# Two of four feed-forward projection chunks moved into the first attention, and half of the row gathers interleaved with the scatters

## The diff under test

The projection of chunks 0 and 1 is written into steps 12 to 17 of the first attention, with queries and keys in banks 6 and 7 and the transposed chunk and its values in bank 5. Their norm is computed by POOL, with an inverse root by three Newton steps in place of the root of ACT; POOL signals DVE, which makes the normed tiles in steps 12 and 14. POOL also makes the third bfloat16 part of chunk 0, which DVE made before. The barrier after the first attention becomes a mark that no engine waits at, twelve filler matmuls of PE in the projection stage go, and the load of B2R stands behind the stores of the parts. In both expert stages POOL issues 8 gathers, and then one gather ahead of each of the first 8 scatters.

```diff
+AHEAD = 8
...
+EARLY_PRE = 2
...
-                if step_ == NT - 2:
-                    pe.wait_ge(ld["b1"], 16)
-                    pe.transpose(bank[6][:, 0:E * FC], B1R, IDF[0:E * FC, 0:E * FC]).then_inc(s["b1_ps"], 1)
+                if step_ == 13:
+                    pe.wait_ge(s["v_ev"], NC)
+                    pre_turn(pe, s_pre, 0)
+                if step_ == 14:
+                    pe.wait_ge(s["q_ev"], NC)
+                    pe.wait_ge(s["k_ev"], NC)
+                    pe.wait_ge(prep["weights"], 1)
+                    pre_queries_keys(pe, s_pre, 0)
+                if step_ == 15:
+                    pe.wait_ge(ld["ffn"], 144)
+                    pre_values(pe, s_pre, 0)
+                if step_ == 16:
+                    pe.wait_ge(s_pre["v_ev"], 1)
+                    pre_turn(pe, s_pre, 1)
+                if step_ == 17:
+                    pe.wait_ge(s_pre["r2"], 2)
+                    pre_queries_keys(pe, s_pre, 1)
+            pre_values(pe, s_pre, 1)
+            pe.wait_ge(ld["b1"], 16)
+            pe.transpose(bank[0][:, 0:E * FC], B1R, IDF[0:E * FC, 0:E * FC]).then_inc(s["b1_ps"], 1)
 
...
                     at_least(act, s["o_ps"], t - 1)
                     act.activation(PT[:, (t % 2) * S:(t % 2) * S + w], bank[2 + t % 2][:, 0:w], ACT.Copy)\
                         .then_inc(s["pt"], 1)
+                t += 1
+                if t == 13:
+                    act.wait_ge(ld["small"], 36 * 16)
+                    pre_x_turned(act, s_pre, 0)
+                if t == 14:
+                    pre_first_part(act, s_pre, 0, 0)
+                    pre_first_part(act, s_pre, 0, 1)
+                if t == 15:
+                    second_part(act, s_pre, 0, 0)
+                if t == 16:
+                    second_part(act, s_pre, 0, 1)
+            act.activation(TABLE[:, 0:1], EPS[:, 0:1], ACT.Sqrt)
+            pre_x_turned(act, s_pre, 1)
             act.wait_ge(s["b1_ps"], 1)
-            act.activation(B1C[:, :], bank[6][:, 0:E * FC], ACT.Copy)
+            act.activation(B1C[:, :], bank[0][:, 0:E * FC], ACT.Copy)
 
...
                                              in1=tile_(X, t), op0=ALU.mult, op1=ALU.add).then_inc(s["done"], 1)
                     if t:
                         dve.wait_ge(s["done"], t)
-                        stats(dve, X, t - 1)
+                        last = stats(dve, X, t - 1)
+                        if t == 4 * EARLY_PRE:
+                            last.then_inc(prep["stats"], 1)
+                if step_ in (12, 14):
+                    dve.wait_ge(s_pre["std"], 1)
+                    ln_hat(dve, s_pre, X, True, 2 * step_ - 24, 2 * step_ - 20)
+                if step_ == 15:
+                    dve.wait_ge(ld["small"], 36 * 16)
+                    dve.wait_ge(ld["ffn"], 144)
+                    pre_rest(dve, s_pre, 0, 0)
+                if step_ == 16:
+                    pre_rest(dve, s_pre, 0, 1)
+                    pre_biased_values(dve, s_pre, 0)
...
                 store_parts(c)
+            if not merged:
+                sp.dma_start(B2R[:, :], bass.AP(a["b2"].tensor, 0, [[0, P], [1, E * P]])).then_inc(ld["moe"], 16)
             for b in range(SLOTS, batches):
...
+        def pre_banks(c):
+
+            return (6, 7, 5) if c < EARLY_PRE else (4 + c % 2, 6 + c % 2, c)
+
+        def pre_turn(pe, s, c):
+            pe.wait_ge(s["hat"], 4 * c + 4)
+            for i in range(4):
+                last = pe.transpose(bank[pre_banks(c)[2]][:, i * P:(i + 1) * P], hat_(4 * c + i), IDF[:, :])
+            last.then_inc(s["xt_ps"], 1)
+
+        def pre_queries_keys(pe, s, c):
+            q, k, _ = pre_banks(c)
+            pe.wait_ge(s["xt"], c + 1)
+            xc = XT[:, c * CH:(c + 1) * CH]
+            pe.matmul(bank[q][:, :], WQ[:, :], xc, start=True, stop=True).then_inc(s["q_ps"], 1)
+            pe.matmul(bank[k][:, :], WK[:, :], xc, start=True, stop=True).then_inc(s["k_ps"], 1)
+
+        def pre_values(pe, s, c):
+            for i in range(4):
+                last = pe.matmul(bank[pre_banks(c)[2]][:, i * P:(i + 1) * P], tile_(XT, 4 * c + i), WV[:, :],
+                                 start=True, stop=True)
+            last.then_inc(s["v_ps"], 1)
+
+        def pre_x_turned(act, s, c):
+            act.wait_ge(s["xt_ps"], c + 1)
+            act.activation(XT[:, c * CH:(c + 1) * CH], bank[pre_banks(c)[2]][:, :], ACT.Identity, scale=G1, bias=BE1)\
+                .then_inc(s["xt"], 1)
+
+        def pre_first_part(act, s, c, i):
+            act.wait_ge(s["k_ps" if i else "q_ps"], c + 1)
+            act.activation(part((QP, KP)[i], c, 0), halves(bank[pre_banks(c)[i]][:, :]), ACT.Identity, bias=(BQ, BK)[i])\
+                .then_inc(s["qa"], 1)
+
+        def pre_rest(dve, s, c, i):
+            dve.wait_ge(s["qa"], 2 * c + i + 1)
+            at_least(dve, s["q_done"], 2 * (c - 2) + i + 1)
+            dve.scalar_tensor_tensor(out=rest(c, i), in0=halves(bank[pre_banks(c)[i]][:, :]), scalar=(BQ, BK)[i],
+                                     in1=part((QP, KP)[i], c, 0), op0=ALU.add, op1=ALU.subtract).then_inc(s["r2"], 1)
+
+        def pre_biased_values(dve, s, c):
+            dve.wait_ge(s["v_ps"], c + 1)
+            dve.tensor_tensor(V[:, c * CH:(c + 1) * CH].rearrange("p (t n) -> p t n", n=P),
+                              bank[pre_banks(c)[2]][:, :].rearrange("p (t n) -> p t n", n=P),
+                              BVR[:, :].rearrange("p (o n) -> p o n", o=1).to_broadcast([P, 4, P]), ALU.add)\
+                .then_inc(s["v_ev"], 1)
+
...
         def ffn_pre_pe(pe, s):
-            for _ in range(DENSE):
-                pe.matmul(bank[7][:, :], IDB[64:P, :], KS[64:P, 0:CH], start=True, stop=True)
...
+            pre_turn(pe, s, 2)
+            pre_turn(pe, s, 3)
+            pe.wait_ge(s["r2"], 3)
+            pre_queries_keys(pe, s, 2)
+            pre_values(pe, s, 2)
+            pe.wait_ge(s["v_ev"], 2)
+            pe.wait_ge(s["r2"], 4)
+            pre_queries_keys(pe, s, 3)
+            pre_values(pe, s, 3)
             pe.wait_ge(s["r2"], 2 * NC)
             b_small_pe(pe)
 
...
         def ffn_pre_act(act, s):
-            ln_twice_act(act, s)
...
+            lo = 4 * EARLY_PRE
+            pre_first_part(act, s, 1, 0)
+            pre_first_part(act, s, 1, 1)
+            act.wait_ge(s["var"], 1)
+            act.activation(tok["c"][:, lo:], tok["var"][:, lo:], ACT.Sqrt, bias=EPS[:, 2:3], scale=1.0 + LN_EPS)\
+                .then_inc(s["std"], 1)
+            act.activation(tok["std"][:, lo:], tok["var"][:, lo:], ACT.Sqrt, bias=EPS[:, 0:1]).then_inc(s["std2"], 1)
+            second_part(act, s, 1, 0)
+            second_part(act, s, 1, 1)
+            for c in (2, 3):
+                pre_x_turned(act, s, c)
+            for c in (2, 3):
+                pre_first_part(act, s, c, 0)
+                pre_first_part(act, s, c, 1)
+            for c in (2, 3):
+                second_part(act, s, c, 0)
+                second_part(act, s, c, 1)
+
+        def ffn_pre_dve(dve, s):
+            lo = 4 * EARLY_PRE
+            ln_variance(dve, s, X, NT - 1, lo, NT)
+            pre_rest(dve, s, 1, 0)
+            pre_rest(dve, s, 1, 1)
+            dve.wait_ge(s["std"], 2)
+            dve_then(dve, dve.reciprocal(tok["rt"][:, lo:], tok["c"][:, lo:]))
+            ln_hat(dve, s, X, True, lo, lo + 4)
+            dve.wait_ge(s["std2"], 1)
+            dve_then(dve, dve.reciprocal(tok["rstd"][:, lo:], tok["std"][:, lo:]))
+            dve.tensor_tensor(tok["c"][:, lo:], tok["c"][:, lo:], tok["rstd"][:, lo:], ALU.mult).then_inc(s["rescaled"], 1)
+            ln_hat(dve, s, X, True, lo + 4, NT)
+            pre_biased_values(dve, s, 1)
+            b_small_repeat(dve)
+            for c in (2, 3):
+                pre_rest(dve, s, c, 0)
+                pre_rest(dve, s, c, 1)
+                pre_biased_values(dve, s, c)
             b_small_blocks(dve)
...
+
+        def early_norm(pool, done):
+            n = 4 * EARLY_PRE
+            st = ST[:, 0:6 * n].rearrange("p (t k) -> p t k", k=6)
+            me, ve, mo, vo = (st[:, :, i] for i in (1, 2, 4, 5))
+            ta, tb, mean, rt, c_ = (tok[x][:, 0:n] for x in ("a", "b", "mean", "rt", "c"))
+            v, y, h = ROOT[:, :], RINV[:, :], RTMP[:, :]
+            done(pool.tensor_tensor(ta, me, mo, ALU.subtract), 0)
+            done(pool.tensor_tensor(tb, ve, vo, ALU.add), 0)
+            done(pool.tensor_tensor(mean, me, mo, ALU.add))
+            done(pool.tensor_scalar(mean, mean, 0.5, None, ALU.mult), 0)
+            done(pool.tensor_tensor(ta, ta, ta, ALU.mult))
+            done(pool.tensor_scalar(ta, ta, float(P // 4), None, ALU.mult))
+            done(pool.tensor_tensor(ta, ta, tb, ALU.add))
+            done(pool.tensor_scalar(v[:, 0:n], ta, (1.0 + LN_EPS) / P, LN_EPS * LN_EPS, ALU.mult, ALU.add), 0)
+            done(pool.tensor_scalar(v[:, n:2 * n], ta, 1.0 / P, LN_EPS, ALU.mult, ALU.add))
```

(60 more changed lines are left out.)

## What the kernel has to compute

```python
x = x + attn_a(layernorm(x))
x = x + ffn(layernorm(x))
x = x + attn_b(layernorm(x))
x = x + ffn(layernorm(x))

def ffn(x):                                   # NH = 16 heads of 8, E = 8 experts
    hn = layernorm(x, ln1_g, ln1_b)
    q, k, v = (heads(hn @ w + b) for w, b in ((wq, bq), (wk, bk), (wv, bv)))
    x = x + merge(softmax(q @ k.T / sqrt(8)) @ v) @ wo + bo
    hn2 = layernorm(x, ln2_g, ln2_b).reshape(-1, 128)
    idx = argmax(hn2 @ gate_w + gate_b)       # one expert per token
    mid = relu(hn2 @ w1[idx] + b1[idx])
    return x + mid @ w2[idx] + b2[idx]
```

## Where the time went without the edit

| what | value |
|---|---|
| median of 3 runs | 675.13 us (674.56 to 678.55) |
| the profiled execution, its own time | 673.95 us |
| its span in the trace | 672.0 us |
| busy share of the span: PE, DVE, ACT, POOL | 86%, 72%, 58%, 34% |
| granted PE clock, mean over the span | 0.928 |
| DMA share from 45 to 50, 85 to 90, 95 to 100 us | 1.05, 0.91, 0.01 |

### One profiled run, no edit

How to read it: one execution, slowest core, us unless ns; L and a number is a source line. 1 busy time by engine, 2 the same in 40 slices (tenths; PEclk the granted TensorE clock), 3 DMA queues, 4 the chain that set the end, 5 groups by cost and what they waited for, 6 DMA issues and landing times.

```text
span 672.0 us, 15127 instructions
## 1 busy us (share of the span) xinstructions
PE 576.0 (86%) x5153; PEld 390.6 (58%) x5157; DVE 485.1 (72%) x1186; ACT 391.1 (58%) x828; POOL 229.3 (34%) x387
## 2 busy tenths in 40 slices
PE   5979889999985899576789998989799999858991
PEld 3756346656544699354456565655455565456991
DVE  5677868888846777688756767687777888456674
ACT  3557167777761465157456767676767777613650
POOL 6905700000000677114333334544222221006761
PEclk9998689999997899679799999999999999976996
DMA  3167653444002111206754434444333540021114
GB/s 99 3 223 210 162 154 81 100 93 87 3 1 63 44 53 49 75 1 166 185 147 94 92 73 110 98 97 110 85 93 81 142 88 3 1 64 42 54 46 141
DMA packets 56403, 59.04 MB, mean 88 GB/s; under 512 B 10344, under 2 KB 49160, under 8 KB 53160
## 3 DMA queue, kind: packets, MB, share of 16 engines
q1 hardware_dynamic: 52968, 52.56, 31.8%
q0 software_dynamic: 2496, 5.12, 2.5%
q10 hardware_dynamic: 864, 0.39, 0.2%
HBM read 38.92 MB, written 18.74 MB: 86 GB/s over the span
## 4 chain that ended last, share of the span: by engine, by line
PE 69%; DVE 11%; ACT 7%; DMA 5%; POOL 3%; issue 3%; SPq 1%; ACTq 0%; DVEq 0%; POOLq 0%
PE bank L789 13%; PE bank L756 11%; PE bank L727 9%; PE bank L1323 6%; PE bank L1334 6%; PE bank L805 3%; PE bank L740 3%; DMA QS<-MT 2%; PE bank L819 2%; ACT PR L885 2%; PE bank L319 2%; PE bank L742 2%; DVE MN L961 2%; PE bank L314 1%; DVE HAT L275 1%
## 5 line engine op out<-in xcount | busy, mean ns | idle before, releaser
L885 ACT ACTIVATE PR<-bank 128x512 f32<-128x512 f32 (+1 forms) x384 | 208.2, 562 | 107.3 <-PE bank L756 97.3
L961 DVE TENSOR_REDUCE MN<-bank 128x2 f32<-128x512 f32 x256 | 167.9, 688 | 47.7 <-PE bank L727 46.1
L756 PE MATMUL bank<-QS,KS 128*128 128x256 bf16 (+1 forms) x768 | 140.9, 266 | 15.0 <-ACT PR L885 10.1
L789 PE MATMUL bank<-PR,VP 128*32 128x256 f32 (+1 forms) x1536 | 116.5, 376 | 2.5 <-POOL PR L1043 1.8
L727 PE MATMUL bank<-KS,QS 126*128 126x256 bf16 x512 | 102.2, 282 | 4.7 <-DVE MN L961 4.2
L756 PEld LDWEIGHTS bank<-QS,KS 128*128 128x128 bf16 x768 | 70.0, 99 | 39.7 <-ACT PR L885 20.3
L948 DVE TENSOR_REDUCE MN<-bank 128x2 f32<-128x512 f32 (+1 forms) x96 | 64.4, 687 | 36.2 <-PE bank L742 35.6
L1054 POOL COPY VP<-V 128x64 f32<-128x64 f32 x64 | 15.0, 240 | 158.1 <-PE bank L789 158.1
L727 PEld LDWEIGHTS bank<-KS,QS 126*128 126x128 bf16 x512 | 43.3, 104 | 39.5 <-DVE MN L961 21.9
L1519 POOL DMA_INDIRECT V<-hat_rows,GIDS x32 | 31.1, 973 | 77.1 <-DVE GIDS L1428 67.9
L789 PEld LDWEIGHTS bank<-PR,VP 128*32 128x32 f32 x1536 | 30.5, 108 | 41.0 <-issue 34.5
(11 more groups left out here) (284 smaller groups left out, 942.3 us busy)
## 6 DMA issues: line engine op xcount, KB each, us to landing
QS<-q_parts SPq DMA_DIRECT2D x66, 192.0 KB
KS<-k_parts SPq DMA_DIRECT2D x66, 192.0 KB
q_parts<-QP SPq DMA_DIRECT2D x24, 192.0 KB, 4.7
k_parts<-KP SPq DMA_DIRECT2D x10, 384.0 KB, 4.8
q_parts<-QP SPq DMA_DIRECT2D x24, 128.0 KB, 4.7
W<-in_w SPq DMA_DIRECT2D x1, 2048.0 KB, 12.5
hat_rows<-HAT SPq DMA_DIRECT2D x8, 256.0 KB, 3.3
XT<-moe_out SPq DMA_DIRECT2D x8, 256.0 KB, 3.6
```

The source lines that it names most:

```text
L756: last = pe.matmul(d, KS[:, bass.ds(slot_of(b) + n * S + kt * P, P)], QS[:, bass.ds(slot_of(b) + n * S + lo, S - lo)], start=True, stop=True)
L789: last = pe.matmul(bank[4 if q < 2 else 7][32 * j:32 * j + 32, lo:S], VP[:, (kt * H + h) * 32:(kt * H + h + 1) * 32], PR[:, (n % 8) * CH + ...
L885: act.activation(PR[:, (n % 8) * CH:(n % 8) * CH + w], bank[2 + n % 2][:, 0:w], ACT.Exp, scale=HEAD_SCALE).then_inc(s["exped"], 1)
L961: dve.tensor_reduce(out=o, in_=bank[n % 2][:, :].rearrange("p (t k) -> p t k", k=S), axis=AX_X, op=ALU.max, negate=True).then_inc(s["maxed ...
```

## Timing with the edit

The edit cost 2.0% of the run time.

The changed kernel takes 688.65 us (median of 10 runs, 686.78 to 694.82) where the kernel before takes 675.42 us beside it: a ratio of 1.0202, 95% interval 1.0163 to 1.0242, or about 13 us more. Ratios and their intervals are taken over the fast runs of both kernels alone, so they are not the quotients of the medians. The profiled execution took 692.04 us with a span of 690.0 us. The forecast was 677 us.

What follows compares the result with a forecast made beforehand. The prediction took a chain of engines through first attention, projection and core start to set the time; a later core less part of a transfer wait gave net about +2 us, 675.1 + 2 = 677 us, 8 in 10 between 670 and 683.

Steps and rivals of the forecast that it cites:

- the start of the core: End of projection stage and warm-up matmuls, before the first core batch: forecast at 64 to 70 us, about 68, 2 us later.
- the attention's end: End of the first attention, 43.3 us before: put near 50 with chunk 1's chain crossing PE, ACT and DVE in order.
- The forecast gain of 8 us: Between first attention and core: taking two of four chunks out of those 22.9 us gains perhaps 8 us there.
- The norm's wait: First attention: POOL's serial norm, about 22 small operations, 5.6 us; DVE stands from about 37 until about 39.5 us.
- The small loads: First attention: ACT's first piece needs the small loads, complete only near 40.5 us, 3.1 us ahead of the barrier.
- The step on DMA: Core's pass to its next batch: a later core meets emptier queues, so part of the 6.53 us wait comes back.
- The step on the gathers: Expert stages: gather plus scatter cost POOL about 2.5 us; PE stays the bound, 0 to 1 us per layer, nothing gained.

## Review

### Why the prediction was wrong

**The main cause.** The time rose by 13 us (ratio 1.0202) because the first attention and the projection behind it, one chain, became longer: counted from a common mark in the first attention (the start of its last copy of keys), the attention ended at 25.1 us where it was 10.7, the core started at 50.1 us where it was 33.6, and its first selection (PE's first matmul with SELT) came at 83.5 us where it was 69.9. These 13.6 us are about as much as the measured loss. The two profiled executions lie 18 us apart; of the rest, 3.8 us lie behind the first selection, where the kernel before with nothing changed but the place of POOL's clearing also took 3.4 us more, and they are not put down to the change. The largest single piece is an order on POOL that nobody in the chain waits for by a semaphore. POOL cleared half of a buffer (5.29 us) right behind the norm it had just handed to DVE, and the third normed tile of DVE lasted 5.32 us instead of 0.34. With that one line moved ahead of the norm the core started 6.8 us and the first selection came 7.2 us earlier; with the same clearing laid over the normed tiles of the kernel before, that kernel became slower by a ratio of 1.0086 (1.0048 to 1.0125).

**The step that failed: the start of the core, forecast at about 68 us, 2 us later.** It came at 83.1, 17 us later, and the attention's end, put near 50 us, came at 58.2. The forecast named the right path, DVE standing for POOL's norm, and sized it at 2.5 us; it was 3.85 us, since the norm's 23 small operations took 6.36 us, about 0.28 us each with the gaps, and not 5.6. What it left out was larger:

- The hold of DVE by POOL's clearing, 4.8 us of tiles and, with the clock behind the idle stretch, 6.8 us at the start of the core. The Trainium skill, "SBUF — State Buffer", section "Who interferes with whom", says that a VectorE tensor_scalar in a two-port mode and a GpSimd instruction take a shared pair of ports for a whole instruction and that the one that comes second fully blocks; it also says that an instruction outside those modes with at most one input in SBUF is not held. The trace agrees on both: the normed tile whose record begins 0.05 us behind that of the clearing was held for the clearing's length, and with the clearing at its earlier place a copy from a bank, which is not in SBUF, kept its 0.69 us. That the normed tiles run in a two-port mode no run shows apart.
- A second hold of the same kind: POOL's third parts of chunk 1 (two of 1.15 us from 67.24 us on) ran beside the normed tiles of chunk 2, which took 2.82 us in place of 1.11, two of them 1.2 us each. No run removed it, so its worth at the end is open.
- The clock. In the kernel before PE worked through the projections without a gap at 1.00. In the changed kernel PE stood idle for 9.27 us, then 1.96 and 1.24 us ahead of chunk 1's products, and later 5.48 us, and behind these gaps its granted clock was 0.50 to 0.54; chunk 1's products took 5.47 us where they take 2.85 at full clock. With the clearing moved and a shorter norm, 66 added matmuls in the gaps kept the clock at 1.00 and brought the core 5.6 us forward, of which 2.4 were left at the first selection. A first filling of 152 matmuls changed nothing (ratio 1.0197): it held the real work about as long as the clock gave back.

**The forecast gain of 8 us from moving two of the four chunks** did not come. From the attention's end to the start of the core the changed kernel needs 25.0 us, the kernel before 22.9. Only chunk 0 had been finished inside the attention: the products of chunk 1 ended at 64.4 us, 6 us after it, and the norm of the last eight tiles waited in DVE's order behind chunk 1's parts. Inside the attention the moved work cost 14.4 us of its end; moving the clearing gave back 4.8, two Newton steps fewer 2.6 more, the added matmuls 1.1 more, and 5.9 us were left.

**The norm's wait,** which the forecast took as the main cost, was a wait that another stood behind. Two of three Newton steps away ended the attention 2.6 us earlier and the core's start moved by 0.4 us, because PE then ran more of chunks 1 and 2 at half the clock: their products took 2.1 us longer.

**The small loads,** forecast to hold ACT's first piece until about 40.5 us, did not bind: the tiles it works on were turned only at 48.7.

**The step on DMA,** that a later core meets emptier queues and gets part of a wait of 6.53 us back, was right in direction: 16.5 us at the core's start became 13.6 at the first selection. That wait, for the maxima of the second batch, left the chain, and one of 4.87 us for those of the first batch came into it. In the other direction the kernel with 66 added matmuls started its core 5.6 us earlier and kept 2.4, as the transfer of the first batch's maxima then took 8.36 us. That the emptier queues alone made the difference is not shown.

**The step on the gathers,** that they cost 0 to 1 us per layer, fits: with the gathers alone in the kernel before the ratio was 0.9999 (0.9950 to 1.0048). A gather and a scatter came every 2.57 us on POOL, forecast at about 2.5.

With the clearing moved, a shorter norm and the 66 added matmuls the kernel still stood at a ratio of 1.0048 (1.0006 to 1.0090). What the last 3.7 us at the start of the core are made of (the rest of the norm's wait, the second hold, the order of chunk 1's pieces) was not separated, and the load of B2R at its new place was not tried alone.

### What to carry to other kernels

Before work is moved into another stage, look at what runs on POOL beside DVE instructions like these normed tiles, a tensor_scalar with source and result in SBUF: a hold needs no semaphore and shows only as one instruction far above the median of its group. Work pulled into a pipelined stage pays by the longest way through the engines, and the gaps that it makes on PE cost a second time through the clock. A stage that becomes earlier can meet transfers that it used to come behind, so read the gain at a place after them.

### What had not been expected of the hardware

One 128x128 float32 tile of DVE lasted 5319 ns beside a clearing of 5.29 us on POOL, and 340 ns without it, while a copy from a bank kept 0.69 us and the statistics of a tile, which read and write SBUF too, 0.28 us beside the same clearing. A serial run of POOL's smallest operations (128x8 and 128x16) costs 0.2 us each and 0.07 to 0.09 us between two that wait for each other.
